# Second attention of a two-layer kernel: order of the first projections, place of the residual tiles, identity products at two seams

## Chip, cores, metric

One Trainium2 chip, 8 cores. Each core runs the same program on its own data, with no exchange between them. The metric is device time in microseconds of the slowest core, the median of several executions.

## What is computed

Two layers on x of 2 sequences x 512 tokens x 256, all in float32:

```python
x = layernorm(x + attention_a(x))       # 16 heads of 16, causal
x = layernorm(x + block_b(x))           # second attention, then a mixture of 4 experts
x = layernorm(x + state_space_c(x))
x = layernorm(x + experts_d(x))         # 8 experts

def block_b(x):                          # 16 heads of 128
    y = layernorm(x, w1, b1)
    q, k, v = y @ wq + bq, y @ wk + bk, y @ wv + bv      # per head
    q, k = q * cos + rotate_half(q) * sin, k * cos + rotate_half(k) * sin
    p = softmax(causal(q @ k.T / sqrt(128)))
    h = x + (p @ v) @ wo + bo
    return h + experts(layernorm(h, w2, b2))
```

## The kernel before

Each core takes one sequence, 512 tokens in four tiles of 128 (NT = 4), and ends with one block of 128 output rows. The program is five blocks of code one after the other: attention a, attention b, the 4 experts, the state-space stage, the end of the 8 experts. Each block has a hand-written instruction list for each engine (TensorE is `pe`, VectorE `v`, ScalarE `act`, GpSimd `pool`, and SyncE `sp`, which issues the DMAs). Nothing reorders them; they meet only at semaphores. A block begins when all engines have ended the one before. The change lies in attention b and at its two ends, the seams.

**Seams.** At the end of attention a, VectorE normalises into `nrm` (L147), TensorE transposes it (L175), and ScalarE and VectorE take the transposes into `xT`, and their rounded high parts into `xh` (L183 to L196). Meanwhile `keep_busy` (L165 to L169) has TensorE multiply a bf16 identity by itself, 128x512, into a bank that nobody reads: 15 times behind these transposes (L428), 12 times behind those at the end of attention b (L787). Six and eight more stand ahead of the transposes.

**High and low parts.** Products that need float32 precision are made from a rounded high part (`_h`, made by ScalarE's copies) and the rest (`_l`, made by GpSimd's subtraction): high x high, high x low, low x high.

**Attention b.** 64 steps, four for each head: step s = 4h + i is query tile i of head h. For each step TensorE makes the scores (`scores`, L694 to L696), VectorE masks them and finds the maximum (L908) and later the inverse of the sum (L913), ScalarE takes the exponential (L833) and scales (L838), TensorE turns the probabilities three steps later (`turn`, L704; LAG = 3), ScalarE takes them out (L844), and once per head TensorE weighs the values (`weigh`, L714).

What a head needs ahead of that: `project(h, c)` (L658 to L669), c = 0 queries and 1 keys, six 128x512 matmuls into a bank of `xb`, three banks used in rotation (`xb_of`); VectorE's `rotate`, three rotary products each (L883 and twice L887; their semaphore is b_parts, 6 for each head); GpSimd's `add_up` (L939), which sums two products into `qk`; ScalarE's high part (`split_head`, L818); GpSimd's low part (`split_heads`, L947). `wait_bank` holds a projection until its bank is read. Weights of head h + 2 are loaded into the pair of buffers `wqk` once the low parts of head h's weights are made; ScalarE's and GpSimd's `split_qk(h)` make their high and low parts (L794, L953). Values are projected for two heads at a time (`values`, L671 to L682; `take_values` on ScalarE; `split_v`).

The table ROTATE says in which step which product of a coming head is made by VectorE: entries are (heads ahead, c, product). `ahead(h, i)` says what TensorE projects behind the scores of step i. Ahead of step 0, TensorE projects head 0, the values of heads 0 and 1, then head 1; VectorE makes the four residual tiles (`norm_apply` into `res`, L147), then all products of heads 0 and 1. In head 0's pass GpSimd adds the output bias to the residual tiles (L978), for the addition after the attention.

The lists, start of TensorE's and of GpSimd's:

```python
for c in range(2):
    project(0, c)
for c in range(2):
    values(0, c)
for c in range(2):
    project(1, c)
...
add_up(0)
split_heads(0)
split_qk(2)
add_up(1)
```

## Time and profile before

| what | us |
|---|---|
| median of three runs (465.46, 466.94, 466.96) | 466.94 |
| the profiled execution | 465.96 |
| its span, slowest core (core 7) | 464.2 |
| its fastest core's span (core 0) | 458.2 |
| TensorE busy, share of the span | 426.8 (92%) |
| VectorE busy | 290.8 (63%) |
| ScalarE busy | 297.7 (64%) |
| GpSimd busy | 200.3 (43%) |

In core 7, attention a runs to 111.2 us, attention b from 111.58 to 304.2, the 4 experts to 342.7, the state-space stage to 436, the rest to 464.2. In rows of the trace a time is in us from the start of the core's span; "[0.45 <-PEq L280]" says that the engine was idle 0.45 us before the instruction and what ended that; PEq is TensorE's instruction queue. Matmuls overlap: their starts lie closer than their durations. The rest of the profile is not needed for what follows.

### The profile page before, as it was taken

To read this page: it belongs to the slowest core of one execution; us is meant where nothing else is said; L and a number is where in the kernel's file an instruction comes from. 1 tells how busy PE (TensorE), PEld (TensorE's weight loads), DVE (VectorE), ACT (ScalarE), POOL (GpSimd) and SP (SyncE) were. 2 spreads that over 40 slices of the span, in tenths; PEclk is the share of its full clock that TensorE was granted. 3 is DMA by queue.
4 is the path that set the end of the run, shared out by engine and by line. 5 is a ranking of instruction groups with operands and counts; after the bars stand their busy time and mean duration, and the time that the engine had idled before them with its cause. 6 is when DMAs were issued, how large, how long until landed. Compare 5 with 4: busy or idle time off the path is not lost. (4 is left out here: it accounts for less than half of the span.)

```text
span 464.2 us, 7773 instructions; the slowest of 8 cores (458.2 to 464.2 us)
## 1 busy us (share of the span) xinstructions
PE 426.8 (92%) x2584; PEld 307.8 (66%) x2584; DVE 290.8 (63%) x765; ACT 297.7 (64%) x697; POOL 200.3 (43%) x189
## 2 busy tenths in 40 slices
PE   3989898889789999999999899999989898899996
PEld 1556556565667878788878788769765465655454
DVE  0475666646884867757767220557757889998422
ACT  1577576821587898988997662067436999994121
POOL 2000000040897877787786310113410799995000
PEclk9999898999999999999999999999999999999999
DMA  7900000002244211102100000050010297000000
GB/s 189 266 3 1 2 1 1 1 1 74 64 119 132 68 55 38 47 24 91 47 0 4 0 1 0 1 196 2 1 48 0 92 297 248 0 2 0 0 3 11
DMA packets 15916, 24.76 MB, mean 53 GB/s; under 512 B 4431, under 2 KB 8419, under 8 KB 15620
## 3 DMA queue, kind: packets, MB, share of 16 engines
q1 hardware_dynamic: 15876, 24.26, 17.3%
q8 instruction: 21, 0.34, 0.3%
q14 instruction: 19, 0.16, 0.1%
HBM read 24.11 MB, written 0.14 MB: 52 GB/s over the span
## 5 line engine op out<-in xcount | busy, mean ns | idle before, releaser
L908 DVE CUSTOM_DVE_ANT_0 psum<-psum,b_future 128x128 f32<-128x128 f32 (+1 forms) x64 | 32.0, 499 | 50.3 <-PE psum L696 49.0
L887 DVE SCALAR_TENSOR_TENSOR b_part<-psum,b_bqk,b_rope 64x512 f32<-64x512 f32 x64 | 48.0, 750 | 2.3
L947 POOL TENSOR_TENSOR b_qk_l<-b_qk,b_qk_h 128x512 fp32r<-128x512 f32 x32 | 40.7, 1287 | 19.6 <-ACT b_qk_h L818 19.1
L939 POOL TENSOR_TENSOR b_qk<-b_part 128x512 f32<-128x512 f32 x32 | 41.0, 1294 | 16.2 <-DVE b_part L887 16.1
L1529 ACT ACTIVATE c_decays<-c_reach,c_nega 128x512 f32<-128x512 f32 x64 | 43.7, 715 | 1.7 <-DVE c_hs L1651 0.2
L833 ACT ACTIVATE b_pr<-psum,b_nmax 128x128 f32<-128x128 f32 (+1 forms) x64 | 34.0, 531 | 16.8 <-DVE b_nmax L908 16.8
L1408 PEld LDWEIGHTS psum<-ident,c_scaled 128*128 128x128 f32 x256 | 27.4, 141 | 21.1 <-POOL c_scaled L1700 14.0
L540 DVE TENSOR_REDUCE a_nmax<-psum 128x2 f32<-128x256 f32 (+3 forms) x32 | 26.3, 821 | 21.2 <-PE psum L356 20.8
L1408 PE MATMUL psum<-ident,c_scaled 128*128 128x128 f32 x256 | 35.0, 279 | 4.9 <-POOL c_scaled L1700 2.5
L480 ACT ACTIVATE a_pr<-psum,a_nmax 128x128 f32<-128x128 f32 (+3 forms) x64 | 33.2, 525 | 5.9 <-DVE a_nmax L540 5.4
L838 ACT ACTIVATE b_pr<-b_pr,b_rsum 128x128 f32<-128x128 f32 (+1 forms) x64 | 36.0, 562 | 0.0
L585 POOL TENSOR_TENSOR b_wqk_l<-b_wqk,b_wqk_h 128x512 fp32r<-128x512 f32 x2 | 2.5, 1268 | 74.4 <-ACT b_wqk_h L491 74.4
L1642 DVE SCALAR_TENSOR_TENSOR c_decays<-c_decays,psum 128x384 f32<-128x384 f32 x64 | 33.3, 522 | 1.4 <-PE psum L1408 1.4
L168 PE MATMUL psum<-ident_bf 128*128 128x512 bf16 x126 | 30.3, 379 | 2.0 <-DVE pre L564 1.7
L734 PE MATMUL psum<-b_wo,b_attT 128*128 128x256 f32 x128 | 29.6, 380 | 1.2 <-ACT b_attT L811 1.2
L365 PE MATMUL psum<-ident,a_pr 128*128 128x128 f32 x160 | 26.3, 299 | 4.6 <-DVE a_prT L547 4.5
L1700 POOL TENSOR_SCALAR c_scaled<-c_duT,c_bT 128x512 f32<-128x512 f32 x45 | 30.4, 693 | 0.0
L1651 DVE TENSOR_TENSOR_SCAN c_hs<-c_decays,c_h,psum 128x128 f32<-128x128 f32 x64 | 29.9, 468 | 0.0
L694 PE MATMUL psum<-b_qk_h 128*128 128x128 f32 (+1 forms) x64 | 24.9, 390 | 3.6 <-POOL b_qk_l L947 3.6
L704 PE MATMUL psum<-ident,b_pr 128*128 128x128 f32 x160 | 27.9, 272 | 0.0
L662 PE MATMUL psum<-xh,b_wqk_h 128*128 128x512 f32 x64 | 25.8, 404 | 1.4 <-POOL b_wqk_l L953 1.0
L734 PEld LDWEIGHTS psum<-b_wo,b_attT 128*128 128x128 f32 x128 | 23.7, 190 | 4.3 <-issue 1.4
(256 smaller groups left out, 1134.2 us busy)
## 6 DMA issues: line engine op xcount, KB each, us to landing
b_wqk<-in_b_wqk SPq DMA_DIRECT2D x16, 256.0 KB, 3.0
d_up<-in_d_wup SPq DMA_DIRECT2D x8, 512.0 KB, 12.7
b_wv<-in_b_wv SPq DMA_DIRECT2D x8, 256.0 KB, 2.7
b_wo<-in_b_wo SPq DMA_DIRECT2D x1, 2048.0 KB, 10.6
d_dn<-in_d_wdn SPq DMA_DIRECT2D x8, 256.0 KB, 12.9
a_wqkv<-in_a_wqkv SPq DMA_DIRECT2D x4, 384.0 KB, 5.8
b_rope<-in_b_rope SPq DMA_DIRECT2D x1, 1024.0 KB, 9.0
m_up<-in_m_wup SPq DMA_DIRECT2D x4, 256.0 KB, 2.9
```

Of the source, the lines that this page charges most:

```text
L480: act.activation(pr[s % 6][:, 0:w], sc_of(u, n)[:, 0:w], ACT.Exp, bias=nmax[:, s:s + 1], scale=1.0, accum_out=ssum[:, s:s + 1]).then_inc(s ...
L734: ins = pe.matmul(op[t][:, 0:D], attT[:, h, t * P:(t + 1) * P], wo[:, h, :], start=(h == 0), stop=(h == B_H - 1))
L833: act.activation(pr[s % (LAG + 1)][:, 0:w], sc[s % 2][:, 0:w], ACT.Exp, bias=nmax[:, s:s + 1], scale=-1.0, accum_out=ssum[:, s:s + 1]).the ...
L838: act.activation(p, p, ACT.Copy, scale=rsum[:, s - 1:s]).then_inc(sem("b_pr"), 1)
L887: ins = v.scalar_tensor_tensor(out=t[lo:lo + half_p, 1, :], in0=xb_of(h, c)[hi:hi + half_p, :], scalar=bqk[lo:lo + half_p, c, 1, h:h + 1], ...
L908: v.tensor_tensor_reduce(out=x, in0=x, in1=future[:, S - w:S], scale=1.0, scalar=-LEAST, op0=ALU.add, op1=ALU.min, accum_out=nmax[:, s:s + ...
L939: pool.tensor_tensor(qk[c][:, :], part[c][:, 0, :], part[c][:, 1, :], ALU.add).then_inc(sem("b_qk"), 1)
L947: pool.tensor_tensor(qk_l[h % 2][c][:, :], qk[c][:, :], qk_h[h % 2][c][:, :].bitcast(F32), ALU.subtract).then_inc(sem("b_qk_lo"), 1)
L1408: ins = pe.transpose(driven(q)[:, j * P:(j + 1) * P], scaled[n % 2][:, j, m * P:(m + 1) * P], ident[:, :])
L1529: act.activation(decayed(q)[:, :], reach[:, m, :], ACT.Exp, scale=nega[:, m, n:n + 1]).then_inc(sem("c_da"), 1)
L1642: v.scalar_tensor_tensor(out=e, in0=e, scalar=1.0, in1=driven(q)[:, 0:PAST], op0=ALU.mult, op1=ALU.mult, accum_out=h0[:, q:q + 1]).then_in ...
L1700: pool.tensor_scalar(scaled[n % 2][:, j, :], duT[:, j, :], bT[:, j, n:n + 1], 0.0, ALU.mult, ALU.add).then_inc(sem("c_scaled_pool"), 1)
```

## The change

1. `keep_busy` behind the transposes: 15 to 7 at the first seam, 12 to 6 at the second.
2. The weights of heads 2 and 3 are loaded by attention a's SyncE list, as soon as the buffers are free.
3. TensorE projects heads 0 and 1, then the values, then head 2's queries, all ahead of step 0; head 2's keys follow in step 1 (before: head 2's queries in step 1, keys in step 3). The banks of head 2 are swapped, and `wait_bank` has waits of its own for heads 1 to 3.
4. ScalarE and GpSimd make the parts of head 2's weights first of all; ScalarE takes the values between head 0's two high parts.
5. VectorE: one more product of head 2 in step 3, and fewer in head 1's first steps (FIRST and SECOND). The residual tiles move from the start to the end of step 6. GpSimd adds the bias in head 1's pass instead of head 0's.

```diff
@@ -299,6 +299,9 @@
                     for dst, name in ((rope, "b_rope"), (bqk, "b_bqk"), (bv, "b_bv")):
                         sp.dma_start(dst[:], a[name]).then_inc(sem("b_small"), 16)
                     sp.dma_start(bo[:, :], a["b_bo"].partition_broadcast(P)).then_inc(sem("b_small"), 16)
+                    for h in range(2):
+                        sp.wait_ge(sem("b_wqk_lo"), h + 1)
+                        sp.dma_start(wqk[h][:, :, :, :], a["b_wqk"][h + 2]).then_inc(sem(f"b_wqk{h}"), 16)
                 @blk.tensor
                 def _(pe):
@@ -425,7 +428,7 @@
                     pe.wait_ge(sem("a_pre"), NT)
                     keep_busy(pe, bank[5], 6)
                     transpose_tokens(pe, nrm, sem("a_nrm"), sem("a_turn2"))
-                    keep_busy(pe, bank[5], 15)
+                    keep_busy(pe, bank[5], 7)
                 @blk.scalar
                 def _(act):
@@ -615,7 +618,7 @@
             def xb_of(h, c):
-                return xb[c + 1 - h % 2]
+                return xb[2 - c] if h == 2 else xb[c + 1 - h % 2]
             def xb_of_values(i, c):
                 return xb[2 * (1 - c)] if i else sc[c]
@@ -630,8 +633,9 @@
                     sp.dma_start(m_b2[:, :], a["m_b2"]).then_inc(sem("m_small"), 16)
                     for h in range(2, B_H):
-                        sp.wait_ge(sem("b_wqk_lo"), h - 1)
-                        sp.dma_start(wqk[h % 2][:, :, :, :], a["b_wqk"][h]).then_inc(sem(f"b_wqk{h % 2}"), 16)
+                        if h >= 4:
+                            sp.wait_ge(sem("b_wqk_lo"), h - 1)
+                            sp.dma_start(wqk[h % 2][:, :, :, :], a["b_wqk"][h]).then_inc(sem(f"b_wqk{h % 2}"), 16)
                         if h % 2 == 0:
                             sp.wait_ge(sem("b_wv_lo"), h // 2)
                             sp.dma_start(wv[:, :, :], a["b_wv"][h // 2]).then_inc(sem("b_wv"), 16)
@@ -646,7 +650,11 @@
                 def _(pe):
                     def wait_bank(h, c):
-                        if h % 2 == 1 and c == 0 and h > 3:
+                        if h < 4 and (h, c) != (3, 0):
+                            held = {(2, 0): 6, (1, 1): 3, (2, 1): 12, (3, 1): 18}.get((h, c), 0)
+                            if held:
+                                pe.wait_ge(sem("b_parts"), held)
+                        elif h % 2 == 1 and c == 0 and h > 3:
                             pe.wait_ge(sem("b_val"), h - 1)
                         elif h % 2 == 0 and c == 1 and h > 2:
                             pe.wait_ge(sem("b_val"), h - 1)
@@ -725,7 +733,9 @@
                         else:
                             if i == 0 and h:
                                 values(h // 2, 1)
-                            if i in (1, 3) and h + 2 < B_H:
+                            if i == 1 and h == 0:
+                                project(2, 1)
+                            if i in (1, 3) and 0 < h < B_H - 2:
                                 project(h + 2, i // 2)
                     def out_project(t, heads):
@@ -755,9 +765,10 @@
                     for c in range(2):
                         project(0, c)
                     for c in range(2):
+                        project(1, c)
+                    for c in range(2):
                         values(0, c)
-                    for c in range(2):
-                        project(1, c)
+                    project(2, 0)
                     FIRST = NT * (B_H - 2)
                     for s in range(B_STEPS):
                         h, i = s // NT, s % NT
@@ -784,7 +795,7 @@
                     keep_busy(pe, bank[4], 8)
                     pe.wait_ge(sem("b_h"), NT)
                     transpose_tokens(pe, nrm, sem("b_nrm"), sem("b_turn2"))
-                    keep_busy(pe, bank[4], 12)
+                    keep_busy(pe, bank[4], 6)
                 @blk.scalar
                 def _(act):
@@ -818,11 +829,11 @@
                         act.activation(qk_h[h % 2][c][:, :], qk[c][:, :], ACT.Copy).then_inc(sem("b_qk_hi"), 1)
                     act.wait_ge(sem("b_small"), 64)
+                    split_qk(2)
                     split_head(0, 0)
+                    take_values(0, 0)
                     split_head(0, 1)
-                    take_values(0, 0)
                     take_values(0, 1)
-                    split_qk(2)
                     for s in range(B_STEPS + LAG):
                         h, i = s // NT, s % NT
                         if s < B_STEPS:
@@ -890,10 +901,11 @@
                             ins.then_inc(sem("b_parts"), 1)
+                    FIRST = ((), (), ((2, 0, 0), (2, 0, 1)), ((2, 0, 2), (2, 1, 0)))
+                    SECOND = (((1, 1, 1), (1, 1, 2)), ((2, 0, 0),), ((2, 0, 1), (2, 0, 2)), ((2, 1, 0), (2, 1, 1)))
                     ROTATE = (((1, 1, 2),), (), ((2, 0, 0), (2, 0, 1)), ((2, 0, 2),)), \
                              (((1, 1, 0), (1, 1, 1)), ((1, 1, 2), (2, 0, 0)), ((2, 0, 1), (2, 0, 2)), ((2, 1, 0), (2, 1, 1)))
                     low_parts(v, own, 0)
-                    norm_apply(v, own, 1, pre, res, sem("a_res"), by=twice[:, 0, :])
                     v.wait_ge(sem("a_zeroed"), 5)
                     v.wait_ge(sem("b_small"), 65)
                     for h in range(2):
@@ -912,9 +924,11 @@
                             v.wait_ge(sem("b_exp"), s)
                             v.reciprocal(rsum[:, s - 1:s], ssum[:, s - 1:s]).then_inc(sem("b_rsum"), 1)
                         if h < B_H:
-                            for ahead, c, piece in ROTATE[h % 2][i]:
+                            for ahead, c, piece in (FIRST, SECOND)[h][i] if h < 2 else ROTATE[h % 2][i]:
                                 if 2 <= h + ahead < B_H:
                                     rotate(h + ahead, c, (piece,))
+                        if s == NT + 2:
+                            norm_apply(v, own, 1, pre, res, sem("a_res"), by=twice[:, 0, :])
                     v.wait_ge(sem("b_hb"), NT)
                     for t in range(NT):
@@ -959,9 +973,9 @@
                         pool.tensor_tensor(wv_l[:, :, :], wv[:, :, :], wv_h[:, :, :].bitcast(F32),
                                            ALU.subtract).then_inc(sem("b_wv_lo"), 1)
+                    split_qk(2)
                     add_up(0)
                     split_heads(0)
-                    split_qk(2)
                     add_up(1)
                     for h in range(B_H):
                         if h + 1 < B_H:
@@ -972,7 +986,7 @@
                             if h % 2 == 0:
                                 split_v(h // 2 + 1)
                             add_up(h + 2)
-                        if h == 0:
+                        if h == 1:
                             pool.wait_ge(sem("a_res"), NT)
                             for t in range(NT):
                                 pool.tensor_tensor(pre[:, t, :], res[:, t, :], bo[:, :], ALU.add).then_inc(sem("b_hb"), 1)
```

The places where the lists move, before and after. GpSimd at the start of attention b: b_qk is the sum of a head's products, b_qk_l its low part, b_wqk_l and b_wv_l low parts of weights, `pre<-res,b_bo` the residual sum. Before:

```order
L939 TENSOR_TENSOR b_qk<-b_part 128x512 x2
L947 TENSOR_TENSOR b_qk_l<-b_qk,b_qk_h 128x512 x2
L953 TENSOR_TENSOR b_wqk_l<-b_wqk,b_wqk_h 128x512
L939 TENSOR_TENSOR b_qk<-b_part 128x512 x2
L947 TENSOR_TENSOR b_qk_l<-b_qk,b_qk_h 128x512 x2
L953 TENSOR_TENSOR b_wqk_l<-b_wqk,b_wqk_h 128x512
L959 TENSOR_TENSOR b_wv_l<-b_wv,b_wv_h 128x512
L939 TENSOR_TENSOR b_qk<-b_part 128x512 x2
L978 TENSOR_TENSOR pre<-res,b_bo 128x256 x4
L947 TENSOR_TENSOR b_qk_l<-b_qk,b_qk_h 128x512 x2
```

With the change:

```order
L967 TENSOR_TENSOR b_wqk_l<-b_wqk,b_wqk_h 128x512
L953 TENSOR_TENSOR b_qk<-b_part 128x512 x2
L961 TENSOR_TENSOR b_qk_l<-b_qk,b_qk_h 128x512 x2
L953 TENSOR_TENSOR b_qk<-b_part 128x512 x2
L961 TENSOR_TENSOR b_qk_l<-b_qk,b_qk_h 128x512 x2
L967 TENSOR_TENSOR b_wqk_l<-b_wqk,b_wqk_h 128x512
L973 TENSOR_TENSOR b_wv_l<-b_wv,b_wv_h 128x512
L953 TENSOR_TENSOR b_qk<-b_part 128x512 x2
L961 TENSOR_TENSOR b_qk_l<-b_qk,b_qk_h 128x512 x2
L967 TENSOR_TENSOR b_wqk_l<-b_wqk,b_wqk_h 128x512
L953 TENSOR_TENSOR b_qk<-b_part 128x512 x2
L992 TENSOR_TENSOR pre<-res,b_bo 128x256 x4
```

Head 2's weights have moved to the front, and the residual sum from before head 2's low parts to before head 3's.

TensorE, from the scores of step 3 (128x512) to those of step 4; b_wqk is a projection, `ident,b_pr` the turn of step 0. Before:

```order
L694 MATMUL psum<-b_qk_h 128x512
L695 MATMUL psum<-b_qk_l,b_qk_h 128x512
L696 MATMUL psum<-b_qk_h,b_qk_l 128x512
L662 MATMUL psum<-xh,b_wqk_h 128x512
L663 MATMUL psum<-xh,b_wqk_l 128x512
L662 MATMUL psum<-xh,b_wqk_h 128x512
L663 MATMUL psum<-xh,b_wqk_l 128x512
L668 MATMUL psum<-xl,b_wqk_h 128x512 x2
L704 MATMUL psum<-ident,b_pr 128x128
L694 MATMUL psum<-b_qk_h 128x128
```

With the change:

```order
L702 MATMUL psum<-b_qk_h 128x512
L703 MATMUL psum<-b_qk_l,b_qk_h 128x512
L704 MATMUL psum<-b_qk_h,b_qk_l 128x512
L712 MATMUL psum<-ident,b_pr 128x128
L702 MATMUL psum<-b_qk_h 128x128
```

The projection of head 2's keys is gone from here; it now stands between the scores of steps 1 and 2.

VectorE in steps 5 to 7: L908 (now L920) masks a step's scores, L913 (L925) is the inverse sum, L883 and L887 (L894 and L898) are rotary products, L147 the residual tiles. Before:

```order
L908 ISA psum,b_nmax<-psum,b_future 128x256
L908 ISA b_nmax 128x1
L913 RECIPROCAL b_rsum<-b_ssum 128x1
L887 SCALAR_TENSOR_TENSOR b_part<-psum,b_bqk,b_rope 64x512
L883 SCALAR_TENSOR_TENSOR b_part<-psum,b_bqk,b_rope 128x512
L908 ISA psum,b_nmax<-psum,b_future 128x384
L908 ISA b_nmax 128x1
L913 RECIPROCAL b_rsum<-b_ssum 128x1
L887 SCALAR_TENSOR_TENSOR b_part<-psum,b_bqk,b_rope 64x512 x2
L908 ISA psum,b_nmax<-psum,b_future 128x512
```

With the change:

```order
L920 ISA psum,b_nmax<-psum,b_future 128x256
L920 ISA b_nmax 128x1
L925 RECIPROCAL b_rsum<-b_ssum 128x1
L894 SCALAR_TENSOR_TENSOR b_part<-psum,b_bqk,b_rope 128x512
L920 ISA psum,b_nmax<-psum,b_future 128x384
L920 ISA b_nmax 128x1
L925 RECIPROCAL b_rsum<-b_ssum 128x1
L898 SCALAR_TENSOR_TENSOR b_part<-psum,b_bqk,b_rope 64x512 x2
L147 TENSOR_SCALAR res<-pre,mv,twice 128x256 x4
L920 ISA psum,b_nmax<-psum,b_future 128x512
```

Step 5 has lost a product of head 2, and the four residual tiles now stand between step 6's products and step 7's mask.

## Rows read from the trace of the kernel before

**Rows 1.** The cores: span and mean granted TensorE clock.

```profile
core 0: 458.2 us, clock 0.999
...
core 7: 464.2 us, clock 0.988
```

**Rows 2.** The page, costliest groups: TensorE lines L168, L694 and L662, with idle time and releaser.

```profile
L168 PE MATMUL psum<-ident_bf 128*128 128x512 bf16 x126 | 30.3, 379 | 2.0 <-DVE pre L564 1.7
...
L694 PE MATMUL psum<-b_qk_h 128*128 128x128 f32 (+1 forms) x64 | 24.9, 390 | 3.6 <-POOL b_qk_l L947 3.6
...
L662 PE MATMUL psum<-xh,b_wqk_h 128*128 128x512 f32 x64 | 25.8, 404 | 1.4 <-POOL b_wqk_l L953 1.0
```

**Rows 3.** Timeline, core 7, TensorE, first seam and heads 0 and 1 (start, us).

```profile
107.74 3.40 PE L168 MATMUL psum<-ident_bf 128*128 128x512 bf16 x15
111.58 0.47 PE L662 MATMUL psum<-xh,b_wqk_h 128*128 128x512 f32 x1 [0.45 <-PEq L280]
...
112.59 0.77 PE L668 MATMUL psum<-xl,b_wqk_h 128*128 128x512 f32 x2
...
114.59 0.28 PE L679 MATMUL psum<-b_wv_h,xh 128*128 128x256 f32 x1
...
117.44 0.39 PE L662 MATMUL psum<-xh,b_wqk_h 128*128 128x512 f32 x1
...
122.55 0.33 PE L694 MATMUL psum<-b_qk_h 128*128 128x128 f32 x1 [2.17 <-POOL b_qk_l L947]
...
140.20 0.33 PE L694 MATMUL psum<-b_qk_h 128*128 128x128 f32 x1 [0.87 <-POOL b_qk_l L947]
```

**Rows 4.** Timeline, core 7, VectorE, the same stretch.

```profile
108.78 0.43 DVE L196 CAST xh<-scratch 128x512 fp32r<-128x512 f32 x1
...
112.71 1.38 DVE L147 TENSOR_SCALAR res<-pre,mv,twice 128x256 f32<-128x256 f32 x4
114.01 0.74 DVE L883 SCALAR_TENSOR_TENSOR b_part<-psum,b_bqk,b_rope 128x512 f32<-128x512 f32 x1
...
119.02 0.75 DVE L883 SCALAR_TENSOR_TENSOR b_part<-psum,b_bqk,b_rope 128x512 f32<-128x512 f32 x1 [0.36 <-PE psum L668]
...
123.71 0.30 DVE L908 CUSTOM_DVE_ANT_0 psum<-psum,b_future 128x128 f32<-128x128 f32 x1
```

**Rows 5.** Timeline, core 7, ScalarE, end of the first seam.

```profile
108.70 0.63 ACT L187 ACTIVATE xh<-scratch 128x512 fp32r<-128x512 f32 x1
```

**Rows 6.** Timeline, core 7, GpSimd, heads 0 to 2.

```profile
116.39 1.30 POOL L939 TENSOR_TENSOR b_qk<-b_part 128x512 f32<-128x512 f32 x1 [9.76 <-DVE b_part L887]
...
120.00 2.50 POOL L947 TENSOR_TENSOR b_qk_l<-b_qk,b_qk_h 128x512 fp32r<-128x512 f32 x2
...
128.67 1.28 POOL L953 TENSOR_TENSOR b_wqk_l<-b_wqk,b_wqk_h 128x512 fp32r<-128x512 f32 x1
...
134.89 2.81 POOL L978 TENSOR_TENSOR pre<-res,b_bo 128x256 f32<-128x256 f32 x4
```

**Rows 7.** Timeline, core 7, TensorE, second seam.

```profile
301.47 2.75 PE L168 MATMUL psum<-ident_bf 128*128 128x512 bf16 x12
304.78 0.47 PE L1081 MATMUL psum<-xh,m_up_h 128*128 128x512 f32 x1 [0.56 <-PEq L623]
```

**Rows 8.** Timeline, core 7, ScalarE, second seam.

```profile
302.37 0.63 ACT L187 ACTIVATE xh<-scratch 128x512 fp32r<-128x512 f32 x1
```

**Rows 9.** Windows, core 7: stretch, length, PE, PEld, DVE, ACT, POOL busy, PEclk, DMA, GB/s.

```profile
30.00:40.00 10.00, 8.80 (x103) 6.61 (x104) 6.90 (x13) 6.35 (x21) 0.00 (x0) 0.83 0.00 1
...
150.00:300.00 150.00, 148.70 (x821) 122.51 (x820) 86.51 (x242) 111.64 (x283) 87.12 (x70) 1.00 0.09 29
```

**Rows 10.** Timeline, core 2, TensorE.

```profile
109.81 0.48 PE L662 MATMUL psum<-xh,b_wqk_h 128*128 128x512 f32 x1 [0.45 <-PEq L280]
...
122.06 0.62 PE L662 MATMUL psum<-xh,b_wqk_h 128*128 128x512 f32 x1 [0.33 <-POOL b_wqk_l L953]
...
304.33 0.47 PE L1081 MATMUL psum<-xh,m_up_h 128*128 128x512 f32 x1 [0.56 <-PEq L623]
```


## Prediction

> **What bounds the kernel now.** I read the cores first. The time is that of the slowest core: core 7 ends at 464.2 us, core 0 at 458.2 [rows 1], and the slow one has three stretches early in the first attention in which the granted clock reads 0.83, a mixture of 2.4 and 1.2 GHz; one is shown [rows 9]. The change does not touch them, so I work on core 7. Then the windows: from 150 to 300 us TensorE is busy 148.7 of 150 us [rows 9]. The second attention is thus bound by TensorE once it is going, and no change of order gains there; what can be gained is TensorE's waiting before that. The page names it: 3.6 us idle at L694 until GpSimd's low parts L947 and 1.0 us at L662 until its L953 [rows 2]. The timelines give the places. Heads 0 and 1 wait for a chain VectorE, GpSimd, ScalarE, GpSimd (rotary products, sum, high part, low part), and TensorE stands 2.17 us before step 0 and 0.87 before step 8 [rows 3]. Last, the seams: after the transposes TensorE runs 15 identity products [rows 3], 12 at the second seam [rows 7], and VectorE and ScalarE, done earlier, wait for its end of block.
>
> **First seam, 15 to 7.** The 15 take 3.40 us [rows 3]; one lasts 0.379 by the page [rows 2] but overlaps the next, so each costs (3.40 - 0.38) / 14 = 0.216. Eight fewer are 1.73 us, and TensorE ends at 109.41. Its cover: ScalarE ends at 108.70 + 0.63 = 109.33 [rows 5], VectorE at 109.21 [rows 4]. TensorE is just still last, so the whole **1.73** is gained. If the block's start had a cost that the slack hides today, the gain would shrink to the 0.45 us idle less, 1.3 [rows 3].
>
> **Second seam, 12 to 6.** (2.75 - 0.38) / 11 = 0.215, six are 1.29. TensorE would end at 302.93, but ScalarE ends at 302.37 + 0.63 = 303.00 [rows 8]. It is last then, and the gain is 304.22 - 303.00 = **1.22** [rows 7].
>
> **The start of the second attention.** I write t for us after its first matmul (111.58). Pieces: two projections took 3.01, so 1.40 each after the first's slow start; the values 2.85 (114.59 to 117.44) [rows 3]; three rotary products 2.33, a fourth of (123.71 - 114.01 - 0.36) [rows 4]; a GpSimd operation 1.25, from 2.50 for two [rows 6]; a copy on ScalarE 0.63 [rows 5].
> - VectorE: without the four residual tiles, which stood from 112.71 to 114.01, the first product starts when the first projection ends, 112.59 + 0.77, so t 1.8 and not 2.4. The wait of 0.36 for head 1's projection goes [rows 4], as that is done at t 4.6. The twelve products end at t 11.2; before, the step 0 mask came at t 12.1. 0.9 gained.
> - GpSimd: head 2's weights come first. ScalarE copies them behind the second projection (t 3.2 to 3.9), GpSimd has them at t 5.2. The first sum then starts at 5.2 instead of 4.8 [rows 6], but the second waits for VectorE until 6.5 anyway, so the low parts end at 6.5 + 3 x 1.25 = 10.3 against 10.9. The moved operation is free.
> - TensorE: four projections to t 5.8, values to 8.65, head 2's queries to 10.05. Step 0 at 10.3 instead of 11.0, having waited 0.3 and not 2.2.
> - Head 2's keys wait for head 1's last product, t 11.25, then steps 2 and 3 to t 14.1. Head 1's low parts: sums 10.3 to 12.8, ScalarE's two copies behind step 1's exponential to t 14.0, low parts 13.5 to 16.0 (before, they ended where L953 starts, 128.67, t 17.1 [rows 6]). So step 4 starts at 16.05 and TensorE waits 1.95 us there. The work that filled this place, head 2's keys, has moved forward.
> - Head 3's low weights follow at t 17.3 (before 129.95, t 18.4 [rows 6]): wait 0.9. Its keys wait for head 2's last product at t 19.9: wait 0.5. VectorE is what is late there, since step 3 now carries one product of head 2 more.
> - The residual sums of GpSimd, 2.81 us [rows 6], no longer lie before head 2's low parts; those end at t 26.4, and step 8 starts when TensorE is free, t 26.95, against 28.62 (140.20) [rows 3]. **1.67** ahead.
> - Given back: the normalised tiles, now in step 6, cost VectorE 1.3 us, so head 3's last product is late and head 4's projection waits 0.27. The residual sums, now in head 1's pass, hold head 4's sums, head 3's low parts and head 5's low weights (t 37.5), and the projection of head 5 waits 0.35 for those. **1.05** remains. From there on TensorE has no gap, so nothing more is won or lost.
>
> DMA: the two weight loads issued earlier land in the first attention, where the queue is idle. What stands behind them, value and output weights, starts some 1 us earlier, in the same order.
>
> Bounds of this third term, which no row shows: above, the 1.67 if nothing is given back and 1.0 more if ScalarE's copies come earlier, 2.6; below, a second wait as long as today's 0.87 on each of two heads, -0.7. I take 1.05.
>
> **Sum.** 1.73 + 1.22 + 1.05 = 4.0 us. The profiled execution has 465.96 us, of which 464.2 are span; it becomes 461.96. It lies 0.98 below the median of the three runs, 466.94, so the forecast for the median is **463.0 us**. A measurement of this kernel can tell about 0.5%, 2.3 us, from no change.
>
> **Rivals.**
> 1. *The clock falls between steps 3 and 5.* There TensorE waits 1.95 and 0.9 us with one short group of scores between. Core 2 shows what that does: behind waits of 2.2 and 0.33 us its projection runs at 0.62 per matmul instead of 0.39 to 0.47, the 1.2 GHz level, and its block takes 304.33 - 109.81 = 194.52 us where core 7 needs 193.20 [rows 3, 7, 10]. Price 1.3 us: 464.3. For it: the new pair of waits is longer than core 2's. Against: six of eight cores kept the clock today. Chance 0.2.
> 2. *The moved tiles collide with GpSimd.* Today the four normalised tiles run while GpSimd is idle (9.76 us before 116.39 [rows 4, 6]); in step 6 it is at work. If each tile waited out one operation, up to 4 x 1.27 = 5.1 us on VectorE, step 7's exponential would be late by as much, and TensorE, which has 1.8 us in hand there, would lose 3.3: 466.3. Against: 128x256 took 406 ns beside 429 for the 128x512 copy of L196, both from SBUF to SBUF [rows 4], so the tile does not use whatever makes the copy fast. Chance 0.06. The Trainium skill (SBUF — State Buffer, "Who interferes with whom") says that tensor_scalar can enter a mode on two ports, and that "Whoever issues first gets the shared pair for the whole instruction; the other **fully blocks**"; by that rule the sum would be the 466.3.
> 3. *The change saves identity products but not time*: the block start costs more when all engines arrive together, and only half of the seams' 2.95 comes: 464.5; with the start of the attention also gaining nothing, 465.5. No seam in this trace has ScalarE last. Chance 0.12.
> 4. *Slower: the clock falls behind the seams.* Around each, TensorE does little but transposes and identity products. A stretch at the lower level costs 2.0 us: core 7 had three and core 0 none, for 6.0 us of span [rows 1, 9]. One at each seam and one at step 4 give 463.0 + 6.0 = 469.0; from two stretches on (467.0) the kernel is slower than before. Against: in front of the falls core 7 was busy 8.8 of 10 us in pieces [rows 9], while behind both seams long dense work follows. Chance 0.05. The Trainium skill (TensorE: Matmul & The Clock Gate, "Part 4: PE-mode transpose") has transposes not counting as busy work, which speaks against taking identity products from just this place; by it the sum would be 469.0.
>
> **How the numbers follow.** The forecast with its bounds has 0.57. Faster by over 0.5% (below 464.6) needs 2.3 of the 4.0 us: 0.54 of the forecast's 0.57, 0.15 of rival 1 and 0.05 of rival 3, 0.74. Within 0.5%: rival 2, the rest of 1 and 3 and the low end of the third term, 0.21. Slower: rival 4, 0.05. The range, 461.3 to 465.8, has the third term's upper bound (463.0 - 1.6) at one end, and rival 3 with a little of the runs' own spread at the other; outside are rivals 2 and 4.
>
> **What would show it.** Right: L168 with x7 and x6 and the first matmul of the attention 0.45 us behind the seven; the wait before step 0 near 0.2 us and a new one near 1.8 before step 4; step 8 some 27.0 us after the first matmul instead of 28.6; the first matmul of the experts 190.9 us after that of the attention instead of 193.2. Wrong: that distance at 192.5 or more, a clock under 1.00 behind a seam, or tiles of L147 longer than 0.41 us.

## The result and the profile after

The changed kernel takes 465.42 us, the median of 20 runs, beside 466.74 us for the kernel before in as many on the same chip: ratio 0.9973, 95% interval 0.9961 to 0.9985, 1.3 us faster. The forecast was 463.0 us, a gain of 4.0. The number lies in the range, but on the other side of the half per cent: this is the case "within 0.5%", which had 0.21. When e1 to e4 below were measured, two to six cores of each stood at a granted clock of 0.81 for some 160 us of attention b, and the mean clocks of the kernel before beside them were as low, so no ratio stands for those four, and they are read from the cores that kept their clock.

The cores of the changed kernel, span and mean granted clock:

```profile
core 3: 464.1 us, clock 0.985
...
core 6: 463.1 us, clock 0.983
core 7: 458.7 us, clock 0.994
```

Core 3 is last. I read core 7 first, since its clock stays full through attention b and since rows 3 to 8 are core 7's. TensorE's timeline there, of both seams and the steps between (start, duration; idle time before it and its releaser in brackets):

```profile
101.14 1.47 PE L168 MATMUL psum<-ident_bf 128*128 128x512 bf16 x6 [1.72 <-DVE pre L567]
...
104.32 1.67 PE L168 MATMUL psum<-ident_bf 128*128 128x512 bf16 x7
106.47 0.47 PE L670 MATMUL psum<-xh,b_wqk_h 128*128 128x512 f32 x1 [0.47 <-PEq L280]
...
116.92 0.33 PE L702 MATMUL psum<-b_qk_h 128*128 128x128 f32 x1 [0.27 <-POOL b_qk_l L961]
...
122.63 0.33 PE L702 MATMUL psum<-b_qk_h 128*128 128x128 f32 x1 [1.78 <-POOL b_qk_l L961]
123.90 0.47 PE L670 MATMUL psum<-xh,b_wqk_h 128*128 128x512 f32 x1 [0.71 <-POOL b_wqk_l L967]
126.53 0.47 PE L670 MATMUL psum<-xh,b_wqk_h 128*128 128x512 f32 x1 [0.43 <-DVE b_part L898]
133.60 0.31 PE L702 MATMUL psum<-b_qk_h 128*128 128x128 f32 x1
136.13 0.39 PE L702 MATMUL psum<-b_qk_h 128*128 128x256 f32 x1 [0.30 <-ACT b_pr L844]
138.05 0.47 PE L670 MATMUL psum<-xh,b_wqk_h 128*128 128x512 f32 x1 [1.29 <-DVE b_part L898]
145.39 0.30 PE L702 MATMUL psum<-b_qk_h 128*128 128x128 f32 x1
...
293.74 1.89 PE L168 MATMUL psum<-ident_bf 128*128 128x512 bf16 x8
...
297.21 1.46 PE L168 MATMUL psum<-ident_bf 128*128 128x512 bf16 x6
299.31 0.47 PE L1095 MATMUL psum<-xh,m_up_h 128*128 128x512 f32 x1 [0.64 <-PEq L626]
```

Three lines of the kernel before, core 7, for the same places (both seams' first identity products, and step 12):

```profile
104.55 1.47 PE L168 MATMUL psum<-ident_bf 128*128 128x512 bf16 x6 [1.72 <-DVE pre L564]
...
149.80 0.31 PE L694 MATMUL psum<-b_qk_h 128*128 128x128 f32 x1
...
298.00 1.89 PE L168 MATMUL psum<-ident_bf 128*128 128x512 bf16 x8
```

Three things are to be seen. Both seams are shorter: from the first of the six identity products to the attention 5.33 us, and from the first of the eight to the experts 5.57 (before 7.03 and 6.78 on core 7). The attention starts as forecast: with t counted from 106.47, step 0 stands at 10.45, step 4 at 16.16 and step 8 at 27.13, which is 1.49 ahead of before [rows 3]. And then two waits come that no row of before has, 0.30 in step 9 and 1.29 ahead of head 4's projection, so that step 12 begins at 38.92; in the kernel before it began at 38.22 (149.80 - 111.58). The 1.49 us ahead have become 0.70 behind. Call D the distance from the first matmul of the attention to that of the experts: 299.31 - 106.47 = 192.84, where 193.20 stood [rows 3, 7] and 190.9 was forecast. From the experts on nothing changed: 458.7 - 299.31 = 159.39, before 159.42.

Why the releaser of the 1.29 us was late shows on VectorE, core 7 (L147 are the four residual tiles, L920 at 134.51 the masked maximum of step 7, and the L898 at 137.15 the product that TensorE waited for):

```profile
131.30 3.29 DVE L147 TENSOR_SCALAR res<-pre,mv,twice 128x256 f32<-128x256 f32 x4
134.51 0.69 DVE L920 CUSTOM_DVE_ANT_0 psum<-psum,b_future 128x512 f32<-128x512 f32 x1
...
135.20 0.73 DVE L894 SCALAR_TENSOR_TENSOR b_part<-psum,b_bqk,b_rope 128x512 f32<-128x512 f32 x1
135.96 0.75 DVE L898 SCALAR_TENSOR_TENSOR b_part<-psum,b_bqk,b_rope 64x512 f32<-64x512 f32 x1
...
137.15 0.75 DVE L898 SCALAR_TENSOR_TENSOR b_part<-psum,b_bqk,b_rope 64x512 f32<-64x512 f32 x1
```

The tiles alone, with the shortest, median and longest in ns:

```profile
L147 DVE TENSOR_SCALAR res<-pre,mv,twice x4: 408/886/1362, 131.3 to 133.2; 128x256 f32<-128x256 f32 x4
```

And GpSimd in the same stretch:

```profile
129.61 1.29 POOL L961 TENSOR_TENSOR b_qk_l<-b_qk,b_qk_h 128x512 fp32r<-128x512 f32 x1 [0.80 <-ACT b_qk_h L829]
131.86 1.29 POOL L961 TENSOR_TENSOR b_qk_l<-b_qk,b_qk_h 128x512 fp32r<-128x512 f32 x1 [0.96 <-ACT b_qk_h L829]
133.12 1.32 POOL L967 TENSOR_TENSOR b_wqk_l<-b_wqk,b_wqk_h 128x512 fp32r<-128x512 f32 x1
134.41 1.33 POOL L953 TENSOR_TENSOR b_qk<-b_part 128x512 f32<-128x512 f32 x1
```

The four residual tiles took 3.29 us and not 1.38 [rows 4]. A median of 886 halfway between 408 and 1362 means two short tiles and two long ones. The first two ran almost wholly while GpSimd was idle, from 130.90 to 131.86; the third began about 131.95, 0.09 us behind the start of L961, and the fourth 0.11 behind that of L967. Each of the two ends 0.15 us after the GpSimd instruction beside it. The rotary products L894 and L898, which read PSUM, have their usual 0.73 and 0.75 though the first ran beside GpSimd's L953.

Three cores (2, 3 and 4) have D of 194.0 instead of 192.8. A window of core 3, whose attention began at 110.65 (columns as in rows 9), shows why:

```profile
143.00:147.00 4.00, 4.00 (x16) 3.48 (x15) 1.09 (x4) 3.46 (x9) 4.00 (x6) 0.57 0.06 22
```

The granted clock reads 0.57 there, nearly all of it at 1.2 GHz, right behind the two new waits. It costs this core 194.02 - 192.84 = 1.2 us. Without it core 3 would end at 462.9, and core 6, at 463.1, would be last: the slowest core loses 1.0 us by it. It counts because it falls on slow cores: four cores begin the attention late, at 109.4 to 110.8, and of these 2, 3 and 4 fell and 6 did not; the other four begin at 105.4 to 106.7, and none of them fell.

### The profile page after: what moved, and what is told of

Its sections match the earlier page's. It is cut to its first block and busy times, and to the rows that moved or that the text cites. A ratio compares the mean times of both kernels' runs of the same rounds, so it can differ in the third digit from the quotient of the medians.

```text
span 464.1 us, 7743 instructions; the slowest of 8 cores (457.7 to 464.1 us)
## 1 busy us (share of the span) xinstructions
PE 426.3 (92%) x2570; PEld 308.2 (66%) x2570; DVE 292.7 (63%) x765; ACT 297.7 (64%) x697; POOL 200.6 (43%) x189
## 5 line engine op out<-in xcount | busy, mean ns | idle before, releaser
L920 DVE CUSTOM_DVE_ANT_0 psum<-psum,b_future 128x128 f32<-128x128 f32 (+1 forms) x64 | 32.0, 499 | 49.3 <-PE psum L704 48.2
L961 POOL TENSOR_TENSOR b_qk_l<-b_qk,b_qk_h 128x512 fp32r<-128x512 f32 x32 | 40.7, 1285 | 20.3 <-ACT b_qk_h L829 19.5
L898 DVE SCALAR_TENSOR_TENSOR b_part<-psum,b_bqk,b_rope 64x512 f32<-64x512 f32 x64 | 48.0, 750 | 2.3
L953 POOL TENSOR_TENSOR b_qk<-b_part 128x512 f32<-128x512 f32 x32 | 41.0, 1293 | 8.2 <-DVE b_part L898 8.1
L588 POOL TENSOR_TENSOR b_wqk_l<-b_wqk,b_wqk_h 128x512 fp32r<-128x512 f32 x2 | 2.5, 1267 | 74.8 <-ACT b_wqk_h L494 74.8
L168 PE MATMUL psum<-ident_bf 128*128 128x512 bf16 x112 | 27.3, 379 | 2.1 <-DVE pre L567 1.7
```

The costliest lines, as they stand in the source:

```text
L898: ins = v.scalar_tensor_tensor(out=t[lo:lo + half_p, 1, :], in0=xb_of(h, c)[hi:hi + half_p, :], scalar=bqk[lo:lo + half_p, c, 1, h:h + 1], ...
L920: v.tensor_tensor_reduce(out=x, in0=x, in1=future[:, S - w:S], scale=1.0, scalar=-LEAST, op0=ALU.add, op1=ALU.min, accum_out=nmax[:, s:s + ...
L953: pool.tensor_tensor(qk[c][:, :], part[c][:, 0, :], part[c][:, 1, :], ALU.add).then_inc(sem("b_qk"), 1)
L961: pool.tensor_tensor(qk_l[h % 2][c][:, :], qk[c][:, :], qk_h[h % 2][c][:, :].bitcast(F32), ALU.subtract).then_inc(sem("b_qk_lo"), 1)
```

## The experiments

Theory A: a residual tile waits while GpSimd works on its 128x512 operands, and that costs time where the mask behind it is due. Theory B: VectorE's new order of products costs, wherever the tiles are. A third, C, came later: GpSimd's sums, moved with the tiles, delay head 3's keys.

**e1_tiles_first.** The changed kernel with the tiles back where they were.

```diff
                     low_parts(v, own, 0)
+                    norm_apply(v, own, 1, pre, res, sem("a_res"), by=twice[:, 0, :])
...
-                        if s == NT + 2:
-                            norm_apply(v, own, 1, pre, res, sem("a_res"), by=twice[:, 0, :])
```

> The changed kernel, but VectorE makes the four residual tiles at the start of attention b again, where GpSimd is idle; the rest is as changed. D is the time from the first matmul of attention b to the first of the experts on a core whose clock does not fall in between: 193.2 us before, 192.8 with the change. Theory A (the four tiles collide with GpSimd's low parts in step 6 and take 3.3 us instead of 1.4): the tiles take 1.4 us, the first product and step 0 come 0.6 us later than with the change, no wait at the projection of head 4, D 191.2, and the kernel 0.8% faster than before in the median (-3.7 us). Theory B (the loss comes from the new order of VectorE's products in head 1's steps, the tiles are harmless): the wait before head 4's projection stays over 0.8 us and D is 192.8 or more.

A core at full clock had D 191.03, with steps 0, 4, 8 and 12 at 11.00, 16.66, 27.64 and 37.20. The later start of step 0 cost 0.5 us, and the loss behind step 8 was gone.

**e2_tiles_spread.** One tile in each of four steps, and GpSimd's sum of each two steps or more behind it.

```diff
-                        if s == NT + 2:
-                            norm_apply(v, own, 1, pre, res, sem("a_res"), by=twice[:, 0, :])
+                        if s in (9, 17, 25, 33):
+                            t = (9, 17, 25, 33).index(s)
+                            v.wait_ge(sem("rstd_ready"), 1 + t // HT)
+                            v.tensor_scalar(res[:, t, :], pre[:, t, :], mv[:, t, 0:1], twice[:, 0, t:t + 1],
+                                            ALU.subtract, ALU.mult).then_inc(sem("a_res"), 1)
...
-                        if h == 1:
-                            pool.wait_ge(sem("a_res"), NT)
-                            for t in range(NT):
-                                pool.tensor_tensor(pre[:, t, :], res[:, t, :], bo[:, :], ALU.add).then_inc(sem("b_hb"), 1)
+                        if h in (3, 5, 7, 9):
+                            t = (3, 5, 7, 9).index(h)
+                            pool.wait_ge(sem("a_res"), t + 1)
+                            pool.tensor_tensor(pre[:, t, :], res[:, t, :], bo[:, :], ALU.add).then_inc(sem("b_hb"), 1)
```

> The changed kernel, but one residual tile each in steps 9, 17, 25 and 33, behind the mask and inverse sum, where VectorE makes no product and then waits for TensorE; GpSimd adds one tile in each of the passes of heads 3, 5, 7 and 9. Theory A: a tile takes 0.4 us, or up to 1.7 if it meets a GpSimd operation, but inside a wait of 2.0 us; step 0 at 10.5 us as with the change, step 12 at 36.6 us after the first matmul instead of 38.9, D 190.4, kernel 4.5 us (1.0%) faster than before. Theory B: D 192.8 or more.

Three cores at full clock: D 190.44 to 190.47, step 12 at 36.70 on core 5. Theory A's number, and VectorE's new order is still in it.

**e3_seams_only.** The kernel before, with `keep_busy` 7 for 15 and 6 for 12, nothing else.

> The kernel before with 7 and 6 identity products behind the transposes and nothing else. Both theories: the seams give 1.7 and 1.2 us, D 192.0 (193.2 less the second seam), the kernel 2.9 us (0.6%) faster. If the clock falls behind the seams for want of identity products, a core shows 0.5 to 0.9 granted clock in the 10 us behind one of them, and the gain is under 1.5 us.

The seams took 5.30 and 5.57, as in the changed kernel. D did not come to the 192.0 expected but to 192.70 to 193.41, since each of the four cores that could be read fell to 0.5 behind the 2.2 us wait before step 0. Part of the seams' gain was lost to that.

**e4_no_seams.** The changed kernel with 15 and 12 identity products.

> The changed kernel with 15 and 12 identity products again, so that only the order of attention b differs from before. Theory A and B both: D 194.0, that is 0.8 us slower than before on a core whose clock stays, and 1.2 us more on cores whose clock falls at the waits of steps 9 and 10; kernel 0.8 to 2 us slower than before (0.2 to 0.4%).

D 194.81 to 195.00, 0.9 above the expectation; here too all cores that could be read had a stretch at 0.5, this time behind the wait before step 4 (step 8 at 28.0 and not 27.1). Whether the kernel is slower than before in the median, as expected, these times cannot tell.

**e5_tiles_moved_alone.** The other direction: the kernel before, whose order of products is the old one, with only the tiles and sums moved.

```diff
-                    norm_apply(v, own, 1, pre, res, sem("a_res"), by=twice[:, 0, :])
...
                                     rotate(h + ahead, c, (piece,))
+                        if s == NT + 2:
+                            norm_apply(v, own, 1, pre, res, sem("a_res"), by=twice[:, 0, :])
...
-                        if h == 0:
+                        if h == 1:
                             pool.wait_ge(sem("a_res"), NT)
```

> The kernel before with one edit: the four residual tiles go from the start of attention b's block into step 6 and GpSimd's sums from pass 0 to pass 1; order of projections, reloads and 15 and 12 identity products as before. Theory A (the tiles collide with GpSimd): the first step begins about 0.5 us earlier than before (10.5 for 10.97), and one or more of the four tiles takes over 1 us instead of 0.41, so that from the attention's first matmul to the experts' first D is 193.2 - 0.5 + up to 1.9, some 193.5 to 194.6 us on cores whose clock stays full; median within 1.5 us above the kernel before. Theory B (VectorE's new order of products costs, not the tiles): tiles at 0.41, D 192.7, median 0.5 us below before.

466.87 us beside 466.21, ratio 1.0008 (0.9991 to 1.0026). D 194.18 on core 3, step 0 at 10.46, but step 12 at 39.13. Its tiles:

```profile
L147 DVE TENSOR_SCALAR res<-pre,mv,twice x4: 407/886/1364, 133.5 to 135.4; 128x256 f32<-128x256 f32 x4
```

Two of them are held for 1.36 us in the old order as well. That is against theory B.

**e6_spread_again**, the kernel of e2, timed.

> The changed kernel with one residual tile in each of steps 9, 17, 25 and 33 and GpSimd's sums in passes 3, 5, 7 and 9, the same kernel as e2_tiles_spread, timed on another chip. Theory A: D 190.4 us on cores at full clock, seams 5.3 and 5.6, so 2.8 + 2.9 = 5.7 us below before where no clock falls: median 460.5 to 462.0 beside 466.7, ratio 0.987 to 0.990. Theory B: a loss of 0.8 us stays in the attention, D 192.8, ratio 0.997 as the changed kernel.

461.72 us, ratio 0.9904 (0.9886 to 0.9922), D 190.4 to 190.5 on the four cores that kept their clock; three others, with a stretch at 0.81 behind step 8, had 191.0 to 191.4, and one with stretches at 0.5 and 0.81 had 193.2. The tiles of core 1, and the second one with GpSimd's sum of the first beside it:

```profile
L933 DVE TENSOR_SCALAR res<-pre,mv,twice x4: 395/967/985, 134.8 to 191.7; 128x256 f32<-128x256 f32 x4
```

```profile
153.76 0.97 DVE L933 TENSOR_SCALAR res<-pre,mv,twice 128x256 f32<-128x256 f32 x1
153.83 0.75 POOL L995 TENSOR_TENSOR pre<-res,b_bo 128x256 f32<-128x256 f32 x1
```

Three of the four were held here too, at 0.97 to 0.99 us, by GpSimd's 128x256 sums, and again each ends 0.15 us behind the GpSimd instruction. It cost nothing, since D is that of e9 below, where none is held: each stands alone in a step in which VectorE had a pause behind it. A collision has a price only where somebody waits for what comes after.

**e7_seams_again**, the kernel of e3, timed.

> The kernel before with 7 and 6 identity products alone, the same kernel as e3_seams_only, timed on another chip. If the seams' gain reaches the end of the span: 2.9 us below before, ratio 0.9937, less 0.6 to 1.0 on the cores whose clock falls behind the wait before step 0 (D 193.2 to 193.4 instead of 192.6), so a median 463.8 to 465.2. If the products saved come back elsewhere in full: ratio 1.000, with D 196.

464.34 us, ratio 0.9944 (0.9922 to 0.9967), D 192.99 to 193.69, all eight cores with the fall behind the wait before step 0. (The 192.6 of the expectation should read 192.0, which is 193.20 - 1.21; D holds only the second seam.) By the ratio the seams alone are worth 2.6 us even so, 1.5 to 3.6 by its interval, where the whole change gave 1.3, 0.7 to 1.8.

**e8_first_again**, the kernel of e1, timed.

> The changed kernel with the four residual tiles back at the start of attention b's block (and GpSimd's sums still in pass 1), the same kernel as e1_tiles_first, timed on another chip. Theory A: D 191.1 us at full clock, 1.7 less than the changed kernel, median 461.0 to 463.0, ratio 0.988 to 0.992. Theory B: D 192.3 or more and the ratio not below 0.996.

463.44 us, ratio 0.9943 (0.9923 to 0.9963): a little short of the expectation. Two cores at full clock had D 190.88 and 190.92; the others 191.49 to 193.05, with readings of 0.5 behind step 4 or 0.81 elsewhere. GpSimd's sums are still in pass 1 here and step 12 is at 37.15 on such a core, so the loss in steps 8 to 12 is not theirs.

**e9_tiles_step9.** All four tiles together in step 9, where both engines have a pause; the sums as in e6.

```diff
-                        if s in (9, 17, 25, 33):
...
+                        if s == 9:
+                            norm_apply(v, own, 1, pre, res, sem("a_res"), by=twice[:, 0, :])
```

> The spread kernel with all four residual tiles together in step 9 instead of one each in steps 9, 17, 25 and 33; GpSimd's sums stay in passes 3, 5, 7 and 9. In the spread kernel's trace GpSimd is idle from 134.95 to 137.11 us there and VectorE from 135.24 to 136.56. Theory A (a tile is held while GpSimd works, and it costs where the mask behind it is due): tiles of 0.40 to 0.55 us, 1.6 to 2.0 us together, step 12 at 36.7 to 37.0, D 190.4 to 190.8 where the clock stays full, ratio 0.989 to 0.993. Theory B (four tiles in one step are too many wherever they stand): step 12 at 38 or later and D 191.5 to 192.8.

461.82 us, ratio 0.9905 (0.9884 to 0.9926), all eight cores with D 190.46 to 190.50. The tiles, then GpSimd and TensorE around them, core 1:

```profile
L147 DVE TENSOR_SCALAR res<-pre,mv,twice x4: 396/409/410, 135.1 to 136.1; 128x256 f32<-128x256 f32 x4
```

```profile
132.71 2.53 POOL L953 TENSOR_TENSOR b_qk<-b_part 128x512 f32<-128x512 f32 x2
137.41 2.55 POOL L961 TENSOR_TENSOR b_qk_l<-b_qk,b_qk_h 128x512 fp32r<-128x512 f32 x2 [2.17 <-ACT b_qk_h L829]
```

```profile
131.98 0.30 PE L702 MATMUL psum<-b_qk_h 128*128 128x128 f32 x1
...
141.53 0.31 PE L702 MATMUL psum<-b_qk_h 128*128 128x128 f32 x1
```

Four tiles in one piece, between two GpSimd instructions (the first tile began in the last 0.1 us of one), none held; from step 8 to step 12 9.55 us, where the changed kernel needed 38.92 - 27.13 = 11.79 and the kernel before 38.22 - 28.62 = 9.60.

**e10_tiles6_sums_spread.** The tiles in step 6 as in the changed kernel, the sums in passes 3, 5, 7 and 9 (the second part of e2's edit).

> The changed kernel with its four residual tiles in step 6 as they are, and only GpSimd's four sums taken from pass 1 to passes 3, 5, 7 and 9. Theory A (the tiles alone cost): tiles three and four of 1.36 us, step 12 at 38.9, D 192.7 to 192.9 at full clock, 194.0 where it falls: ratio 0.995 to 0.999. Rival C (GpSimd's sums of 2.8 us ahead of head 3's low keys are the loss): step 12 at 36.7 to 37.5 and D 190.4 to 191.4.

D 192.67 to 192.75 on five cores, 193.98 and 194.00 on two with the fall at t 32.5 (and 193.59 on one with a fall behind step 4), step 12 at 38.96 on core 0: but for 0.1 us of D the loss is there without the sums in pass 1, and theory C falls. The median is 466.00 us. The ratio, 0.9996 (0.9981 to 1.0012), is 1.0 us more than the changed kernel's, though D is no longer. It was taken on another chip, and why it differs stays open.

**e11_gpsimd_held.** The deciding one: e10 and a wait that keeps GpSimd away from the tiles, which themselves stay where they are.

```diff
                             if h >= 2:
                                 pool.wait_ge(sem("b_scores"), NT * (h - 1))
+                            if h == 2 and c == 1:
+                                pool.wait_ge(sem("a_res"), NT)
```

> The kernel e10 with one wait more: GpSimd does not begin the second half of head 2's low part (the instruction beside tile three) before all four tiles are written. The tiles stand in step 6 and in one block as in the changed kernel. Theory A (GpSimd's instructions hold the tiles): four tiles of 0.41 us, 1.4 to 1.7 together instead of 3.29; GpSimd one instruction about 1.1 later; step 8 up to 0.7 later than 27.13, step 12 at 37.2 to 37.8; D 190.9 to 191.5. Theory B (the tiles are slow there for another reason, as a transfer or ScalarE): tiles of 1.36 us again and D 192.8 or more.

462.69 us, ratio 0.9921 (0.9898 to 0.9943), D 191.04 to 191.11 on all eight cores. VectorE, GpSimd and TensorE of core 0:

```profile
130.14 1.38 DVE L147 TENSOR_SCALAR res<-pre,mv,twice 128x256 f32<-128x256 f32 x4
131.44 0.69 DVE L920 CUSTOM_DVE_ANT_0 psum<-psum,b_future 128x512 f32<-128x512 f32 x1
```

```profile
128.45 1.29 POOL L963 TENSOR_TENSOR b_qk_l<-b_qk,b_qk_h 128x512 fp32r<-128x512 f32 x1 [0.81 <-ACT b_qk_h L829]
131.69 1.27 POOL L963 TENSOR_TENSOR b_qk_l<-b_qk,b_qk_h 128x512 fp32r<-128x512 f32 x1 [1.95 <-DVE res L147]
```

```profile
133.01 0.33 PE L702 MATMUL psum<-b_qk_h 128*128 128x128 f32 x1 [0.34 <-POOL b_qk_l L963]
...
142.61 0.31 PE L702 MATMUL psum<-b_qk_h 128*128 128x128 f32 x1
```

GpSimd waits for the tiles, and the tiles take 1.38 us instead of 3.29, in the same place and at the same time, with ScalarE's work beside them as before. Step 8 is 0.6 us late for it, and step 12 still comes 1.6 us earlier than in the changed kernel. Adding a wait made the kernel faster than e10 by 3.3 us, measured together (medians 462.69 and 466.00, ratios 0.9921 and 0.9996). Of these, 1.6 us are D at full clock; the fall that two cores of e10 had in step 9, 1.3 us, is gone as well.

**e12_spread_old_seams.** The spread kernel with 15 and 12 identity products.

> The spread kernel with 15 and 12 identity products at the seams again, as the kernel before has them. If the seams' saving is worth its length whatever stands between: seam 1 7.03 us, seam 2 6.78, D 191.6 at full clock, and a median 2.9 us above the spread kernel, ratio to before 0.9955 to 0.9975. If the longer runs of identity products keep the clock up in the attention: no core falls below full clock there, and the ratio comes to 0.993 or less.

465.25 us, ratio 0.9975 (0.9954 to 0.9996), 3.4 us above e9, measured together. The seams' lengths account for (7.03 - 5.33) + (6.78 - 5.57) = 2.9. The clock is there for the rest: seven of eight cores fell behind the wait before step 4 and had D 192.47 to 192.60, the one that did not had 191.70. TensorE of core 1, and a window right behind it:

```profile
122.97 0.33 PE L702 MATMUL psum<-b_qk_h 128*128 128x128 f32 x1 [1.78 <-POOL b_qk_l L964]
```

```profile
124.80:128.00 3.20, 3.20 (x12) 2.61 (x11) 2.13 (x7) 1.84 (x5) 2.63 (x3) 0.51 0.11 20
```

More identity products did not keep the clock up in the attention.

## Why the prediction was wrong, point by point

- **First seam, 1.73.** Measured 1.70. The seven take 1.67 us, the attention starts 0.47 behind them.
- **Second seam, 1.22.** Measured 1.21. The forecast had ScalarE last, by 0.07 us. Its L187 of core 7 does end last, at 298.12 + 0.63 = 298.75, where TensorE is done at 298.67:

```profile
298.12 0.63 ACT L187 ACTIVATE xh<-scratch 128x512 fp32r<-128x512 f32 x1
```

- **The attention up to step 8.** Forecast: step 0 at t 10.3, step 4 at 16.05 after 1.95 us of waiting, head 3's projection 0.9 and keys 0.5, step 8 at 26.95. Measured: 10.45, 16.16 after 1.78, 0.71, 0.43 and 27.13, so 1.49 us ahead of before for a forecast 1.67. The walk through four engines was right to 0.2 us.
- **Given back, 0.27 and 0.35: the step that failed.** Its term for the tiles, 1.3 us on VectorE, was mis-sized. "The normalised tiles, now in step 6, cost VectorE 1.3 us, so head 3's last product is late and head 4's projection waits 0.27." The place and the waiting instruction were right. The tiles cost 3.29, and TensorE waited 1.29 there and 0.30 in step 9. From step 8 to step 12 it lost 2.2 us against before (11.79 for 9.60). That is more than the 1.6 us of idle time in the rows, because matmuls overlap while they follow closely and not across a wait: step 9 starts 0.55 later than in e9 and head 4's projection 2.0 later. The forecast's own slack fits, as an estimate: it let 1.3 us on VectorE cost 0.27, so 1.0 were in hand, and 3.29 - 1.0 = 2.3. The 0.35 for head 5's projection did not come (steps 12 to 16 took 9.49 us for 9.40 before). Without the collision (e9) nothing was given back in this stretch, and the attention, from its first matmul to the eight identity products, took 184.89 us (core 1) for 193.20 - 6.78 = 186.42 before: 1.53 gained where 1.05 was forecast. With the collision it took 293.74 - 106.47 = 187.27, 0.85 lost. Forecast and measurement differ by 1.05 + 0.85 = 1.9 us, and that is the whole miss of D (192.84 for 190.9).
- **Why it failed.** Rival 2 was the right mechanism and had a chance of 0.06, because 406 ns beside the copy's 429 [rows 4] was taken as proof that a tile needs nothing that GpSimd holds. Rows 4 and 6 could not prove that: the four tiles there ran while GpSimd was idle, and a duration says how long an instruction takes alone, not what it shares. The trace of before had a better witness, earlier on the same core. L129 is a tensor_scalar on VectorE too, from SBUF to SBUF; it took 0.61 us beside GpSimd's L588 and 0.17 alone, on all eight cores:

```profile
101.82 1.26 POOL L588 TENSOR_TENSOR b_wv_l<-b_wv,b_wv_h 128x512 fp32r<-128x512 f32 x1
```

```profile
102.50 0.61 DVE L129 TENSOR_SCALAR twice<-mv 128x2 f32<-128x2 f32 x1
...
105.21 0.17 DVE L129 TENSOR_SCALAR twice<-mv 128x2 f32<-128x2 f32 x1
105.35 0.73 DVE L147 TENSOR_SCALAR scratch<-pre,mv,twice 128x256 f32<-128x256 f32 x2
```

  Not every GpSimd instruction holds a tile: the two L147 of the last line have 0.41 us each, though GpSimd's L161, 128x4, runs beside them from 105.53 for 1.11 us. The Trainium skill (SBUF — State Buffer, "Who interferes with whom") says that tensor_scalar can take the pair of ports that VectorE shares with GpSimd, and that the later one is fully blocked. The trace agrees as to the waiting, with 1.36 for 0.41 us and GpSimd's own 1.29 unchanged; the two L147 beside L161 do not fit. Whether the ports are the cause no run shows, only that GpSimd's 128x512 and 128x256 instructions hold the tiles. Rival 2's own price, 3.3 us, was too high: two of four tiles were held, not four, since GpSimd paused 0.96 us there, for 1.9 us on VectorE and 2.2 on TensorE. Its 1.8 us in hand were too many: by them 3.29 us of tiles would cost 1.5. Its time, 466.3, was nearer to the 465.42 than the forecast.
- **Rival 1, the clock between steps 3 and 5.** Not in the profiled run of the changed kernel, in which it fell on three cores behind step 9's waits, for 1.2 us; but at the place named it fell on one or more cores of each of e1, e2, e4, e6, e8, e10 and e12, for 0.9 us in e12 (192.59 for 191.70).
- **Rival 3, seams that save products but not time.** No: 1.7 and 1.2 in every run with seven and six products.
- **Rival 4, the clock behind the seams.** No core of the changed kernel shows it: up to t 32 the eight have the same step starts within 0.1 us, and from the experts' first matmul to the end of the span all take 159.4. That transposes don't count as work (the Trainium skill, TensorE: Matmul & The Clock Gate, "Part 4: PE-mode transpose") cannot be told from these runs; half the identity products were enough at both places.

The sum as measured at full clock: 1.70 + 1.21 - 0.85 = 2.1 us. The profiled run's slowest core gives back 1.0 of it by the clock, and 1.1 is near the 1.3 of the medians. (The two profiled executions themselves differ by 0.1 us only, since core 3 of the changed kernel comes to the first seam 0.8 us later than core 7 of the one before.) The same sum without the collision, 1.70 + 1.21 + 1.53 = 4.4 us, is e9's measurement (0.95% of 466.27). So the change was worth 4.4 us, and the place of four small instructions took some 3 of them (4.2 between e10 and e9, measured together): 2.4 at full clock, and the rest, as far as the profiled cores tell, by way of the clock. e9 is faster than both kernels, and e6 equals it. The third term alone was sized low for e9, 1.05 for 1.53, since the 0.62 to be given back did not come and step 8 was 0.18 later than forecast. That 465.42 us lies inside the range is luck: the range reaches to 465.8 for rival 3's sake, which did not come, and the collision stood outside of it.

## What to carry to other kernels

Before an elementwise step moves to a place where GpSimd is at work, take the trace's rows of both engines for the new place and price the step as if each of its instructions waited out one of GpSimd's; a duration from a place where GpSimd is idle does not bound it. Look in the trace for an instruction of the same kind that has a GpSimd instruction beside it, as L129 had. What waited here are tensor_scalar instructions from SBUF to SBUF; the rotary products, which read PSUM, took 0.73 and 0.75 us beside GpSimd and without, and L134, the statistics of a tile in SBUF, 0.43 beside GpSimd's 128x512 L585 and alone. What then decides is what is due behind it: the held tiles of e6 cost nothing, those of step 6 2.2 us. And a new wait of TensorE is priced with what the clock may do behind it, as a second term of some 1 us on some of the cores.

## What was not expected of the hardware

- Which cores fall, and where, changes with things far away. The wait of 1.78 us before step 4 is the same in e6, e9, e11 and e12. In e9 and e11 no core fell behind it and in e6 one, but with eight more identity products 15 us before the wait (e12) seven of eight did. The changed kernel and e4 differ in the same way, none of eight and all six that could be read. The shorter seam did the reverse for the old order: of the kernel before cores 2 [rows 10] and 5 fell behind the 2.2 us before step 0 and the other six kept their clock, of e7 all eight fell. What rules this was not settled.
- A fall to 0.5 costs 0.8 to 2.0 us of D: 193.96 - 193.20 = 0.8 on core 5 of the kernel before, 0.9 in e12, 1.2 in the changed kernel, 195.89 - 194.18 = 1.7 on two cores of e5, and 192.42 - 190.44 = 2.0 on core 4 of e2, which like those of e5 stayed at 0.5 longer than the others. A stretch at 0.81 cost 0.6 to 0.9 on three cores of e6.
- The collision is one-sided here. GpSimd's instruction takes 1.29 to 1.33 us with a held tile beside it and 1.27 to 1.30 without, and the VectorE instruction carries nearly all of it. The nearest to the reverse case is L961 of the changed kernel: it began at 131.86 with some 0.2 us of the second tile still to run, and took its usual 1.29.
